# A gather's first two orders spread by TensorE, products that wait for each piece, and a third load by itself

### What is the reference?

```python
inds_sorted = _sorted_indices(coords.transpose(0, 2, 1))   # 4 argsorts (Morton, Hilbert keys) of 512 points, per batch
inds_list = [_window_inds(s) for s in inds_sorted]         # windows of 10 neighbours in each sorted order
...
neigh = gather(feats, inds)                                # per layer: features of the neighbours
gf = jnp.concatenate([jnp.broadcast_to(center, (B, N, k, C)), neigh - center], axis=-1)
```

### What does the change do?

Layer 0's first two batches of orders are put into `first_orders` at the end of `sort_and_prepare`: a matmul with one column of the identity, repeated 128 times, as weights copies one row of `order` to all partitions of a PSUM bank, and ScalarE and VectorE copy it to SBUF. The store of `order` to DRAM stays. The gather then loads from the third batch on in both layers, and the queue issues the fourth load when the third has landed. TensorE's wait for all four comparisons of a batch becomes one for each. GpSimd's clears of five tiles come ahead of its first two weight loads instead of behind them.

```diff
-        order = sb("order", [ROWS, N], F16)
+        order, one_hot = sb("order", [ROWS, N], F16), sb("one_hot", [ROWS, ROWS], F16)
...
             for n, (name, i, m) in enumerate(loads):
-                if n == 2:
+                if n == 0:
                     for tile in (g["apart_points"][:], g["by_head"][:].rearrange("p t h c -> p (t h c)"), g["zeros"][:],
...
+            act.wait_ge(ident_ready, 1)
+            nc.scalar.activation(one_hot[:], g["ident"][0:ROWS, 0:ROWS], ACT.Copy).then_inc(one_hot_ready, 1)
+            for b in range(2):
+                for m in range(2):
+                    act.wait_ge(spread_ready, METHODS * b + m + 1)
+                    nc.scalar.activation(g["first_orders"][:, b, m], turned[m][:].rearrange("p c n -> p (c n)"), ACT.Copy)\
+                        .then_inc(on_scalar, 1)
...
+            pe.wait_ge(one_hot_ready, 1)
+            pe.wait_ge(order_ready, 1)
+            pe.wait_ge(middle_ready, RT)
+            for b in range(2):
+                for m in range(METHODS):
+                    if b:
+                        pe.wait_ge(on_scalar if m < 2 else on_vector, m % 2 + 1)
+                    row = one_hot[:, m * B + b:m * B + b + 1].broadcast_to([ROWS, P])
+                    mm(turned[m][:].rearrange("p c n -> p (c n)"), row, order[:], start=True, stop=True).then_inc(spread_ready, 1)
...
+            for b in range(2):
+                for m in range(2, METHODS):
+                    dve.wait_ge(spread_ready, METHODS * b + m + 1)
+                    vec.tensor_copy(g["first_orders"][:, b, m], turned[m][:].rearrange("p c n -> p (c n)")).then_inc(on_vector, 1)
...
-        early = 2 if layer == 1 else 0
+        early = 2
...
                 load_orders(sp, g, ordered[:, b % ORDERS], b, order_in[b % ORDERS])
+                if b == early:
+                    sp.wait_ge(order_in[b], 16)
...
             def one_batch(b):
-                pe.wait_ge(hot_ready, 4 * (b + 1))
                 for c in range(4):
+                    pe.wait_ge(hot_ready, 4 * b + c + 1)
                     for s in range(3):
```

More of the change, by code:

```diff
@@ L180, in sort_and_prepare @@
         step, var_ready, normed_ready = sem("step"), sem("var_ready"), sem("normed_ready")
+        one_hot_ready, spread_ready, on_scalar, on_vector = (
+            sem("one_hot_ready"), sem("orders_spread"), sem("orders_on_scalar"), sem("orders_on_vector"))
         code_ready, keys_in, order_ready, stored = sem("code_ready"), sem("keys_in"), sem("order_ready"), sem("stored")
```

### Where does the old version spend its time?

The page is one execution under the profiler, slowest core; times in us unless marked ns, Lnnn a source line. Parts: engine busy times, 40 slices in busy tenths (PEclk is TensorE's granted clock), DMA queues, the critical chain, the costliest instruction groups (busy, mean ns, idle before and its releaser), DMA issues. The chain is left out here.

```text
span 1426.0 us, 112351 instructions
## 1 busy us (share of the span) xinstructions
PE 1133.5 (79%) x51039; PEld 821.1 (58%) x51050; DVE 1030.5 (72%) x2629; ACT 720.3 (51%) x1417; POOL 749.5 (53%) x619
## 2 busy tenths in 40 slices
PE   3410397999999999679689999999999995164998
PEld 3300134676666766523478888888888883052443
DVE  7999596999999999868456666666666664845341
ACT  5620034666666666423467777777777772022330
POOL 4020014999999999411457777777676760010120
PEclk9755699999999999979799999999999997556999
DMA  7410462223222232266355555555555554002001
GB/s 224 152 30 4 104 144 52 72 73 77 70 72 72 74 76 60 50 150 129 79 127 144 142 143 143 144 144 141 145 144 145 137 136 91 0 3 60 1 1 30
DMA packets 95845, 135.03 MB, mean 95 GB/s; under 512 B 19741, under 2 KB 88953, under 8 KB 95737
## 3 DMA queue, kind: packets, MB, share of 16 engines
q1 hardware_dynamic: 83160, 109.70, 31.2%
q10 hardware_dynamic: 10048, 13.06, 4.3%
q0 software_dynamic: 2528, 11.01, 2.3%
HBM read 42.67 MB, written 4.26 MB: 33 GB/s over the span
## 5 line engine op out<-in xcount | busy, mean ns | idle before, releaser
L987 POOL TENSOR_TENSOR probs<-exps,point_inv 128x480 f32<-128x480 f32 x352 | 358.8, 1040 | 172.1 <-DVE point_inv L1238 162.2
L933 POOL TENSOR_TENSOR shared<-sorted_rows,centre 128x960 f16<-128x960 f32 x170 | 322.5, 1897 | 0.3
L1011 ACT ACTIVATE room<-ps_mapped 128x512 f32<-128x512 f32 x352 | 205.8, 595 | 77.2 <-PE ps_mapped L1124 77.1
L1156 PE MATMUL outs<-probsT,room 128*32 128x30 f32 x16896 | 227.2, 198 | 11.5 <-issue 10.5
L1018 ACT ACTIVATE probsT<-ps_probsT 128x512 f32<-128x512 f32 x352 | 189.7, 589 | 64.0 <-PE ps_probsT L1134 63.8
L1156 PEld LDWEIGHTS outs<-probsT,room 128*32 128x32 f32 x16896 | 196.8, 110 | 36.4 <-issue 28.9
L1134 PE MATMUL ps_probsT<-ident,probs 128*128 128x128 f32 x1408 | 191.3, 279 | 28.5 <-issue 25.7
L1225 DVE TENSOR_REDUCE row_max<-scores 128x32 f32<-128x320 f32 x176 | 84.6, 480 | 170.2 <-PE scores L1102 170.2
L1102 PE MATMUL scores<-by_head,apart_points 128*30 128x40 f16 x16896 | 184.3, 186 | 13.5 <-issue 7.4
L1102 PEld LDWEIGHTS scores<-by_head,apart_points 128*30 128x30 f16 x16896 | 161.6, 92 | 40.6 <-ACT apart_points L1049 18.9
L1134 PEld LDWEIGHTS ps_probsT<-ident,probs 128*128 128x128 f32 x1408 | 152.9, 142 | 41.1 <-issue 31.9
(11 more groups left out here) (327 smaller groups left out, 1401.2 us busy)
## 6 DMA issues: line engine op xcount, KB each, us to landing
by_head<-shared SPq DMA_DIRECT2D x704, 60.0 KB, 4.9
twice<-shared SPq DMA_DIRECT2D x258, 120.0 KB
ordered<-orders_scratch SPq DMA_DIRECT2D x30, 512.0 KB, 8.5
twice<-shared ACTq DMA_DIRECT2D x94, 120.0 KB, 2.6
centre<-feats_scratch SPq DMA_DIRECT2D x64, 128.0 KB
sorted_rows<-in_L_ffn_down_wq POOLq DMA_DIRECT2D x4, 896.0 KB, 4.8
sorted_rows<-in_L_ffn_gate_wq POOLq DMA_DIRECT2D x4, 768.0 KB, 6.0
sorted_rows<-in_L_ffn_up_wq POOLq DMA_DIRECT2D x4, 768.0 KB, 5.2
```

Source lines behind the costliest of these rows:

```text
L933: ins = eng.tensor_tensor(vectors[:, n % VSLOTS].rearrange("p (s c j) -> p s c j", s=STRIPS, j=WIN), unit_rows(sorted_rows, n), unit_centr ...
L987: gp.tensor_tensor(probs[:, n % 2, groups, 0:BLK].rearrange("p b (q j) -> p b q j", q=TRI), exps[:, n % 2, groups].unsqueeze(2).broadcast_ ...
L1011: sc.activation(mapped[:, n % 2, k * PER_MAP:(k + 1) * PER_MAP, :], ps_mapped[k % 2][:].rearrange("p (b o) -> p b o", o=O), ACT.Copy).then ...
L1156: ins = mm(outs[slot][go * O + oh * C:go * O + (oh + 1) * C, gh * DATA + e * BLK:gh * DATA + (e + 1) * BLK], mapped[:, slot, strip * SUBS ...
```

### How long did it take before?

| what | value |
|---|---|
| time, median of 3 runs | 1431.87 us (1431.85 to 1435.78) |
| the profiled execution's own time | 1427.92 us |
| its span | 1426.0 us |
| busy: PE, DVE, POOL, ACT | 1133.5, 1030.5, 749.5, 720.3 us |
| DVE comparisons `hot`, line 669 (orders loaded) | 120 of 791 ns mean |
| ACT copy of 128x512 from PSUM, line 1011 | 595 ns |
| load of one batch's orders, issue to landing | 8.5 us median, 30 loads |

### What happened to the run time?

Change in run time: +0.30%.

The changed kernel takes 1436.22 us, median of 20 runs (1433.96 to 1439.73), beside 1432.51 us for the kernel before in as many runs: a ratio of 1.0030, 95% interval 1.0021 to 1.0038. It is 3.7 us slower.

What follows compares the result with a forecast made beforehand. The first gather's start was taken as bound by missing orders, then by TensorE's own chain. First gather, second gather and front sum to 1431.9 - 7.5 - 1 - 2 = 1421.4 us, range 1416 to 1427.5.

Steps and rivals of the forecast that it cites:

- alone in the queue, lands within some 6 us: First gather: the third load, alone in the queue, lands within some 6 us, bringing the third batch to about 166.5 us.
- removes some: Second gather: the lone third load removes some of its 2.88 us wait.
- may hold a part back: First gather: later loads may hold back part of the gain, which is counted as -7.5 us.
- leave later: Second gather: the fourth to sixth loads leave later, counted inside the -1 us.
- the danger: Both gathers: lone load empties the queue, costing each 4 us; with late weights delaying the sort, 1437 us; slower 0.04.
- The first gather's 7.5 us: First gather: two loads leave the path, third batch starts near 166.5 instead of 175.37 us; -7.5 us.
- the chain behind it: First gather after its start: the chain is TensorE's own, so a shift there should reach the end in full.
- The preparation: Before the first gather: spreading matmuls and copies outlast the store of the orders, charged 2 us.
- The second gather's 1 us: Second gather: finer wait gives about 2 us at the start, later loads leave later; -1 us.
- the seventh: Second gather: the seventh load was already waited for 4.25 us before the change.
- The front's 2 us: Kernel's front: clears ahead of the weight loads end some 2 us earlier, as does a three-element VectorE operation; -2 us.
- The weights: Front: weights arrive about 4 us later, expected to end just before the keys need ScalarE.

### Why was the prediction wrong?

I forecast 1421.4 us, 10.5 us faster, as the sum of three terms: 7.5 us from the first gather, whose first two order loads the change takes off the path; 1 from the second, where TensorE starts after one comparison instead of four; 2 from the kernel's front, where GpSimd's clears come earlier. The kernel became 3.7 us slower, 1436.2 against 1432.5.

**The main cause.** It is the wait that leaves the third load alone in the queue: the fourth is issued only when the third has landed. With only that wait taken out of the changed kernel it ran in 1422.7 us, 0.48% below the kernel before (0.31 to 0.66%), which took 1430.4 us beside it, while with it the kernel is 0.30% above; with only that wait put into the kernel before, it ran in 1443.6 us, 0.87% above (0.56 to 1.17%). By the traces the wait costs 5.4 us in the first gather and 8.0 in the second.

**The step that failed.** I reckoned that the load, "alone in the queue, lands within some 6 us", and that in the second gather it "removes some" of the 2.88 us for which VectorE waited. Both took the first load's 7.6 us in the first gather, with three more loads in line behind it, for a time that company had lengthened. It was not: alone it took 8.4 us in both gathers, and in the second it took 8.4 us before the change as well, with two others behind it. What the loads behind gain from being in line is their own landing: the fourth came about 4 us after the third in the second gather before (629.43 after 625.28 us, by the comparisons) and 8.7 us after it with the wait. The later loads were put off as well: the sixth was issued 14.9 us after the second gather's first, instead of 7.9 before the change. So the wait bought nothing. The sum held no charge of its own for this delay, only "may hold a part back" and "leave later" inside the terms of 7.5 and 1 us; the forecast named the danger aside, at 4 us a gather, and gave a slower kernel a chance of 0.04. It was 5.4 and 8.0, and about half of the 8.0 is a cost that the forecast left out, the lower clock below.

The Trainium skill, in DMA: Bandwidth & Descriptors, section Anatomy of one DMA — SWDGE (gpsimd) path, fits a transfer as 2.0 us plus its bytes over 436 GB/s, for transfers that GpSimd's queue issues; as an estimate this would be 3.2 us for 512 KB. In the changed kernel's trace two 512 KB loads of weights on GpSimd's queue landed 3.9 and 4.1 us after their issue, somewhat above that; the load of orders, on SyncE's queue, took 8.4 us, so the fit is no guide to it. The same page's section Rules for kernel authors advises issuing a DMA early and waiting on its semaphore late. The trace agrees: taking the early wait out gave 13.4 us in the two gathers.

**The first gather's 7.5 us** was right in mechanism and too large. The third batch was to reach TensorE at about 166.5 us instead of 175.4, and it did, at 165.6. I took the chain behind it for TensorE's own, so that the shift would reach the end nearly in full; that step failed. Without the lone load the gather, counted from the end of sorting, is 4.9 us shorter (74.7 against 79.6). The preparation grew by 2.7 us in the changed kernel instead of 2 (eight matmuls in 3.57 us at a granted clock of 0.50, then copies until 155.1, the gather at 156.0), and the loads take back the rest: with TensorE no longer waiting at the start, VectorE waited 3.56 us for the sixth batch's orders in the kernel without the lone load.

**The second gather's 1 us** came out as a loss of 5.2; without the lone load it is a gain of 2.8, near the 2 us of the finer wait. The batch that was waited for 4.25 us before the change, and that I called the seventh, is the sixth by the order of the comparisons: its load is issued behind four loads of other data, `centre`, and the lone wait put that load off too, by 7 us. The finer wait alone, put into the kernel before, gave those 2 us (71.1 to 69.1 there, and 1426.8 us for the kernel, 0.24% faster, 0.02 to 0.45%).

**The front's 2 us** was half right. A three-element VectorE operation had ended with GpSimd's last clear, and with the clears 2 us earlier it took 0.33 us instead of 2.30. But VectorE's first reduction, released by the coordinates, starts at 8.35 us instead of 7.62, and sorting ends 1.0 us earlier. The coordinates' arrival followed no edit: over the six kernels that reduction started between 6.59 and 8.35 us, and the 6.59 are of the changed kernel without the lone load, whose front is the same. There the operation again ended with the last clear, at 11.5 us, and sorting ended 1.3 us earlier than before. The weights, which now arrive later, were out of ScalarE's way at 67.4 us, as the sort keys' transfers began at 67.1, so they cost at most a few tenths.

**The lower clock** was a consequence. In the changed kernel the fourth batch took 5.07 and 5.19 us instead of 2.77, after TensorE had idled over 4 us: the granted clock in these stretches was 0.54 and 0.52, most of each at the lower level (1.2 GHz). It also did so with the lone load alone and the old wait for four pieces, 5.22 us after a gap of 4.53, and did not with the finer wait alone, where the fourth batch took 2.77 and 2.82 us. In the second gather the fourth batch's 5.19 us and the eighth's 4.18 are 3.8 us together above 2.77 each; without the lone load no batch there, from the third on, took over 2.82. The gap's length alone did not decide: batches took 2.77 to 2.82 us after gaps of 2.09 to 2.19 us in the kernel before and without the lone load, but 4.18 after 2.08 in the changed kernel, and 4.46 after 1.50 in the first gather without the lone load.

### What carries over to other kernels?

Before a load is put first and alone, ask what its landing time is made of: where the first of several loads takes as long as one by itself, those in line behind it cost it nothing, and a wait between them only puts off everything behind it. When several parts are changed together, price each by the stage that it touches: here one line outweighed the three others together. And an earlier start is worth only what the next supply allows: with the spreading by TensorE alone, 7 us at the third batch became 3.4 at the end of the first gather.

### What did the runs show of the hardware?

A load of 512 KB, which copies the same 4 KB into each of 128 partitions, took 8.4 us on an otherwise empty queue, some 62 GB/s; 65 GB/s were counted while it ran (616.5 to 624.8 us, changed kernel). In the kernel without the lone load 208 GB/s were counted from 616.5 to 633.5 us, which is 6.5 us after its second gather had begun, so with several loads under way. A queue of such loads thus moves three times what one of them does alone, but not from its start: while the first load was on its way, 98 GB/s were counted in that gather (610.0 to 617.7 us), with two more loads issued behind it. What holds a single load to its rate was not found out. It isn't the queue alone, since the 1024 KB load of `x` on the same queue landed 5.6 us after its issue in the changed kernel and 9.1 in the kernel before.
